# Other units for the steps of a batch in the cross-attention loop, and the swap of weight sides in three parts

## What was changed

Steps of a batch stand at other units of the loop, up to five units earlier (slots of batch i - 4 at unit 0 instead of 5, for example), and those of batch 12 that stood behind the loop are partly in it. The first activation of the shared expert's gate comes ahead of the swap, and the swap's six copies are called two by two between the last routing steps.

```diff
@@ -1663,32 +1663,29 @@
                         cross_shift_transposes(pe, i + 1)
                     if i + 2 < B:
                         cross_max_scores(pe, i + 2, u)
-                    if u == 0 and 0 <= i - 4 < LATE:
-                        route_logits(pe, i - 4)
-                    if u == 1 and 0 <= i - 2 < B:
-                        turn_values(i - 2)
+                    if u == 2 and 0 <= i - 2:
+                        turn_back(i - 2)
                     if u in (2, 4) and 0 <= i - 1 < B:
                         values(i - 1, u // 2 - 1)
                     if u == 6:
                         ctx_transposes(i)
-                    if u == 6 and 0 <= i - 2 < B:
-                        turn_back(i - 2)
-                    if (i, u) == (3, 1):
+                    if (i, u) == (3, 0):
                         route_counting(pe)
-                    if u == 4 and 0 <= i - 4 < LATE:
-                        route_rank(pe, i - 4)
-                    if u == 6 and 0 <= i - 3 < LATE:
+                    if u == 1 and 0 <= i - 3:
                         route_turn(pe, i - 3)
-            route_logits(pe, 12)
-            turn_values(B - 2)
+                    if u == 3 and 0 <= i - 3:
+                        route_logits(pe, i - 3)
+                    if u == 7 and 0 <= i - 1:
+                        turn_values(i - 1)
+                    if u == 7 and 0 <= i - 3:
+                        route_rank(pe, i - 3)
+            route_turn(pe, 13)
             values(B - 1, 0)
             values(B - 1, 1)
-            route_rank(pe, 12)
-            route_turn(pe, 13)
             route_logits(pe, 13)
             turn_back(B - 2)
+            route_rank(pe, 13)
             turn_values(B - 1)
-            route_rank(pe, 13)
             route_turn(pe, 14)
             turn_back(B - 1)
             route_logits(pe, 14)
@@ -1740,30 +1737,31 @@
                         query(4)
                     if u == 4 and i + 5 < B:
                         query(i + 5)
-                    if u == 7 and 0 <= i - 3 < LATE:
-                        route_keep_turned(act, i - 3)
                     if u == 7:
                         keep_values(i)
                     if u == 6 and 0 <= i - 1 < B:
                         keep_pv(i - 1)
-                    if u == 1 and 0 <= i - 4 < LATE:
-                        route_keep(act, i - 4)
-                    if u == 4 and 0 <= i - 3 < LATE:
+                    if u == 0 and 0 <= i - 3:
                         route_row(act, i - 3)
-            route_keep(act, 12)
+                    if u == 2 and 0 <= i - 3:
+                        route_keep_turned(act, i - 3)
+                    if u == 4 and 0 <= i - 3:
+                        route_keep(act, i - 3)
+            route_row(act, 13)
             keep_pv(B - 1)
-            route_row(act, 13)
             route_keep_turned(act, 13)
             route_keep(act, 13)
             route_exps(act, 0)
+            shared_gate(act, 0)
             route_row(act, 14)
+            swap_weights(act, 0)
             route_keep_turned(act, 14)
             route_keep(act, 14)
+            swap_weights(act, 1)
             route_row(act, 15)
             route_keep_turned(act, 15)
             route_keep(act, 15)
-            shared_gate(act, 0)
-            swap_weights(act)
+            swap_weights(act, 2)
             for n in range(EARLY):
                 shared_keep(act, n)
             route_exps(act, 1)
@@ -1803,33 +1801,30 @@
                 for u in range(XH):
                     if i + 2 < B:
                         cross_reduce_max(dve, i + 2, u)
-                    if i >= 3 and u in (0, 1, 3):
-                        ln_part(dve, i - 3, (0, 1, None, 2)[u])
-                    if u == 4 and 0 <= i - 2 < B:
+                    if i >= 2 and u in (4, 6, 7):
+                        ln_part(dve, i - 2, {4: 0, 6: 1, 7: 2}[u])
+                    if u == 1 and 0 <= i - 2:
                         normalised(i - 2)
-                    if u == 7 and 0 <= i - 2 < B:
+                    if u == 3 and 0 <= i - 2:
                         residual(i - 2)
-                    if (i, u) == (2, 3):
+                        next_stats(i - 2)
+                    if (i, u) == (2, 2):
                         count_masks(dve)
-                    if (i, u) == (3, 2):
+                    if (i, u) == (3, 0):
                         count_keep(dve)
-                    if u == 2 and 0 <= i - 4 < LATE:
-                        route_choose(dve, i - 4)
-                    if u == 5 and 0 <= i - 4 < LATE:
+                    if u == 5 and 0 <= i - 3:
+                        route_choose(dve, i - 3)
+                    if u == 0 and 0 <= i - 4:
                         route_slots(dve, i - 4)
-                    if u == 7 and 0 <= i - 2 < B:
-                        next_stats(i - 2)
-            route_choose(dve, 12)
-            ln_one(dve, B - 3)
+            route_slots(dve, 12)
             route_maxima(dve, 0)
             normalised(B - 2)
-            route_slots(dve, 12)
             residual(B - 2)
             next_stats(B - 2)
+            route_choose(dve, 13)
             ln_one(dve, B - 2)
-            route_choose(dve, 13)
+            route_slots(dve, 13)
             normalised(B - 1)
-            route_slots(dve, 13)
             residual(B - 1)
             next_stats(B - 1)
             ln_one(dve, B - 1)
@@ -2109,21 +2104,20 @@
                 nc.scalar.activation(routed[:, NS, 0:E], routed[:, NS, 0:E], ACT.Exp, bias=neg_top[:, NS:NS + 1])
             nc.scalar.activation(sig[:, lo:hi], routed[:, lo:hi, E], ACT.Exp, scale=-1.0).then_inc(S("route_exp"), 1)
 
-        def swap_weights(act):
+        def swap_weights(act, part):
 
             sides = up_res[:].rearrange("p (b k i) -> p b k i", k=4, i=I)
             aside = got_rows[:, 0:16, :].rearrange("p g (h i) -> p (g h) i", i=I)
             halves = [slice(32, 64), slice(0, 32)]
-            act.wait_ge(S("ld_up_res"), ended("ld_up_res") + 16 * 16)
-            act.wait_ge(S("xpv_done"), B)
-            for h in halves:
-                nc.scalar.copy(aside[:, h, :], sides[:, h, 1, :]).then_inc(S("sides_swapped"), 1)
+            if part == 0:
+                act.wait_ge(S("ld_up_res"), ended("ld_up_res") + 16 * 16)
+                act.wait_ge(S("xpv_done"), B)
             for n, h in enumerate(halves):
-                act.wait_ge(S("sides_swapped"), n + 1)
-                nc.scalar.copy(sides[:, h, 1, :], sides[:, h, 2, :]).then_inc(S("sides_swapped"), 1)
-            for n, h in enumerate(halves):
-                act.wait_ge(S("sides_swapped"), n + 3)
-                nc.scalar.copy(sides[:, h, 2, :], aside[:, h, :]).then_inc(S("sides_swapped"), 1)
+                if part:
+                    act.wait_ge(S("sides_swapped"), 2 * part + n - 1)
+                out, src = ((aside[:, h, :], sides[:, h, 1, :]), (sides[:, h, 1, :], sides[:, h, 2, :]),
+                            (sides[:, h, 2, :], aside[:, h, :]))[part]
+                nc.scalar.copy(out, src).then_inc(S("sides_swapped"), 1)
 
         def shared_gates(dve, n):
             lo, hi = EXP_PARTS[n]
```

## The computation

```python
x = x + attn(_layernorm(x), ...)                       # block-sparse self-attention, 32 heads
# cross-attention: 8 heads over the channels, keys = values = ctx_2048
qk  = jnp.einsum('bdm,bdn->bmn', qh, kh) * scale
sm  = jax.nn.softmax(qk, axis=-1)
ret = jnp.einsum('bmn,bcn->bcm', sm, vh)
x = x + ret
# experts
probs = jax.nn.softmax(router_logits, axis=-1)
topk_w, topk_idx = lax.top_k(probs, K)                 # K = 8 of E = 64, weights normalised
hdn = jax.nn.silu(x @ gw) * (x @ uw)                   # for each expert
acc = acc + c[:, None] * (hdn @ dw)
out = expert_out + jax.nn.sigmoid(x @ shared_expert_gate_w) * shared_out
```

## Where the time went without the edit

| | |
|---|---|
| time, median of 3 runs | 889.09 us (887.45 to 891.78) |
| the profiled execution: its own time, its span | 890.74 us, 888.9 us |
| PE busy | 818.3 us (92%) |
| DVE busy | 630.6 us (71%) |
| ACT busy | 519.6 us (58%) |
| POOL busy | 494.4 us (56%) |
| full batches of the cross loop, 484 to 505 us: DVE / PE / ACT / POOL busy | 18.91 / 18.12 / 13.80 / 16.38 of 21 us |
| 581 to 614 us (behind the loop): DVE / PE busy, granted clock | 20.29 / 23.31 of 33 us, 0.50 |
| max reductions L1543, 128 of them | 85.7 us busy, 9.4 us idle before them |

### One profiled run, no edit

The page is one execution under the profiler, slowest core; times in us unless marked ns, Lnnn a source line. Parts: engine busy times, 40 slices in busy tenths (PEclk is TensorE's granted clock), DMA queues, the critical chain, the costliest instruction groups (busy, mean ns, idle before and its releaser), DMA issues.

```text
span 888.9 us, 20049 instructions
## 1 busy us (share of the span) xinstructions
PE 818.3 (92%) x6317; PEld 644.1 (72%) x6317; DVE 630.6 (71%) x1858; ACT 519.6 (58%) x1101; POOL 494.4 (56%) x721
## 2 busy tenths in 40 slices
PE   4987999999999999997988888649999999999998
PEld 3766777777777777775665665427999999999665
DVE  6856687777878878778989998673382355555765
ACT  1432767676676666755766656464766665565321
POOL 3686667667566688510067777673000166666771
PEclk9995999999999999999999999856999999999899
DMA  6210111321222212136778885756788799999731
GB/s 163 70 32 4 53 54 53 89 86 55 61 85 62 87 51 62 25 89 155 208 222 265 251 251 173 249 176 213 213 239 248 223 309 308 321 316 320 236 112 52
DMA packets 126036, 138.65 MB, mean 156 GB/s; under 512 B 25318, under 2 KB 111910, under 8 KB 125934
## 3 DMA queue, kind: packets, MB, share of 16 engines
q1 hardware_dynamic: 89390, 81.79, 32.9%
q0 software_dynamic: 11520, 31.47, 11.1%
q10 hardware_dynamic: 25024, 24.12, 7.8%
HBM read 76.34 MB, written 60.83 MB: 154 GB/s over the span
## 4 chain that ended last, share of the span: by engine, by line
PE 68%; DVE 22%; issue 3%; DMA 2%; POOL 2%; ACT 1%; SPq 1%; DVEq 0%; ACTq 0%; POOLq 0%
PE bank L2397 6%; DVE xmax L1543 6%; PE bank L2422 6%; PE bank L2376 4%; PE bank L772 4%; PE bank L2218 3%; PE bank L774 3%; PE bank L2419 3%; PE bank L724 3%; PE bank L2394 3%; PE bank L801 3%; PE bank L713 2%; PE bank L805 2%; PE bank L2198 2%; PE bank L431 2%
## 5 line engine op out<-in xcount | busy, mean ns | idle before, releaser
L2587 POOL DMA_INDIRECT got_rows<-ys,slot_idx x120 | 115.5, 963 | 145.5 <-DMA ys<-xn 99.6
L962 ACT ACTIVATE probs<-bank 128x512 f32<-128x512 f32 x192 | 113.8, 604 | 85.2 <-PE bank L774 48.1
L1858 POOL DMA_INDIRECT xs<-xrow,slot_idx x120 | 115.8, 965 | 43.4 <-issue 28.9
L1710 ACT ACTIVATE probs<-bank 128x512 f32<-128x512 f32 x128 | 74.2, 596 | 44.1 <-PE bank L1610 42.8
L1543 DVE TENSOR_REDUCE xmax<-bank 128x2 f32<-128x512 f32 x128 | 85.7, 683 | 9.4 <-PE bank L1533 8.7
L772 PE MATMUL bank<-query,keys 128*128 128x256 f32 x256 | 82.5, 346 | 0.5 <-ACT probs L962 0.4
L1085 DVE TENSOR_REDUCE blockmax<-bank 128x32 f32<-128x512 f32 x96 | 63.2, 687 | 26.6 <-PE bank L724 26.6
L2672 DVE SCALAR_TENSOR_TENSOR X<-got_rows,left,X 128x256 f32<-128x256 f32 x120 | 57.9, 482 | 6.4 <-DVE X L2672 0.5
L1610 PE MATMUL bank<-query_x,keys_x 114*128 114x512 f32 x128 | 57.5, 455 | 2.8 <-DMA query_x<-xshift 2.3
L1533 PE MATMUL bank<-keys_x,query_x 112*128 112x256 f32 x256 | 56.1, 303 | 4.0 <-DVE xmax L1543 3.1
L2530 DVE TENSOR_TENSOR xrow<-owner,bank 128x256 f32<-128x256 f32 x60 | 25.3, 421 | 47.2 <-ACT owner L2477 30.0
(11 more groups left out here) (411 smaller groups left out, 2413.6 us busy)
## 6 DMA issues: line engine op xcount, KB each, us to landing
ys<-y_tile ACTq DMA_DIRECT2D x62, 256.0 KB
xs<-zero_b SPq DMA_DIRECT2D x16, 512.0 KB, 3.2
up_res<-in_w_up SPq DMA_DIRECT2D x16, 512.0 KB
ys<-xn ACTq DMA_DIRECT2D x30, 256.0 KB
keys_x<-key_rows_x SPq DMA_DIRECT2D x32, 192.0 KB
ctx_in<-in_ctx SPq DMA_DIRECT2D x32, 128.0 KB, 2.4
key_rows_x<-ctx_hi SPq DMA_DIRECT2D x256, 16.0 KB, 1.5
query_x<-xq_rows_hi SPq DMA_DIRECT2D x64, 64.0 KB
```

The costliest lines, as they stand in the source:

```text
L962: nc.scalar.activation(probs[:, u, :], SCORE[u % 2][:], ACT.Exp, scale=SCALE)\
L1710: nc.scalar.activation(probs4[b % 2][:, u, :], XSCORE[n % 2][:], ACT.Exp, scale=XSCALE)\
L1858: nc.gpsimd.indirect_dma_start(out=xs, out_offset=bass.IndirectOffsetOnAxis(ap=slot_idx[:, r, k:k + 1], axis=0), in_=xrow[r % XROW_RING], ...
L2587: nc.gpsimd.indirect_dma_start(out=got_rows[:, g % GOT_RING, :], out_offset=None, in_=ys[0:T * (E + 8 * r + 8), :], in_offset=bass.Indirec ...
```

## On the chip

Run time went up by 3.2%.

| | before | after |
|---|---|---|
| time, median | 890.13 us (887.45 to 891.78, 4 runs) | 919.15 us (918.05 to 920.82, 4 runs) |
| ratio to before, 95% interval | | 1.0319 (1.0284 to 1.0353) |
| the profiled execution: its own time, its span | 890.74 us, 888.9 us | 918.42 us, 916.6 us |
| first to last score of the cross loop (L1610) | 156.4 us | 188.7 us |
| last score to the first expert tile turned | 52.5 us | 50.9 us |

The stretches are from the starts of two rows in each trace: L1610 runs from 404.4 to 560.8 us before and from 403.3 to 592.0 us after, and the first turn of a tile starts at 613.37 and 642.95 us. The whole loss, and more, lies in the loop: 32.3 us. The tail gained 1.6 us and what follows 1.9 us; the loop started 1.1 us earlier.

The account below looks back on a forecast made before the run. The prediction took VectorE and TensorE to bind together where the change acts. It summed 889 + 9 + 1.5 - 2 to about 897 us and said 895, since VectorE may hide some of the gap; range 884 to 902.

Parts of the forecast that it names:

- Slower, since steps packed one unit apart starve VectorE in unit 3: Cross loop, slot_idx to the next awaited maximum: 3.5 us against 2.1 us of VectorE work, so 1.4 us idle; slower 0.58.
- 0.9 us more a batch, over ten full batches 9 us: Full batches i = 4 to 13: VectorE idles 1.4 us instead of 0.47, 9 us more in all.
- took 2 us off, since VectorE might hide some of the gap: Elsewhere in the batch VectorE may hide some of the gap: 895 us instead of about 897.
- 1 to 2 us more in i = 2 and 3: Loop batches i = 2 and 3, ahead of the full ones: 1 to 2 us more.
- The tail gains 2 us, 1 us of it from sends that start earlier and end TensorE's wait for a tile: Behind the loop: 1 us from the tail, 1 us from sends five units earlier, against TensorE's 1.1 us wait.
- The swap leaves the end but holds up batch 14's row: Tail: first swap copies, 3.68 us a pair, now stand between a row and its turn; logits 14 come hardly earlier.
- VectorE catches up and the time is 884 us: Loop keeps its pace, tail without routing batch 12 and swap gives 4 to 6 us: 884 us; faster 0.2.

## Looking back

### Why the prediction missed: the mechanism was there, its size was not

The kernel became 29 us slower (919.15 against 890.13 us), and all of it lies in the cross loop, which grew by 32.3 us. The main cause is the place of the first half of the values, 1.07 us of TensorE work, in unit 2, right behind steps that wait for VectorE. TensorE comes out of such a wait without a lead, does the values first, and VectorE, which sets the pace, has no maximum to take until the max scores behind them: its idle time ahead of the maxima went from 9.4 to 36.0 us. With the values moved to units 4 and 5 and all else as after, the idle time was 13.1 us and the kernel took 902.22 us. TensorE's clock, lowered behind the new waits, made the same stretch longer still and is 12.4 of the 32.3 us: with the waits filled with matmuls that nothing needs, the clock stayed at 1.00 in the full batches and the kernel took 906.99 us. At full clock a batch took 12.0 us with the values behind the waits and 10.9 us with them moved, a difference about as long as the values themselves.

With only the cross-attention steps moved, and the routing left, the kernel took 907.1 us with the values' first half in unit 2 and 897.03 us with it in unit 3. In the ten full batches this is 11.6 us, of which 6.5 us are idle time of VectorE and 5.1 us its busy time, mostly small operations that took longer beside one of GpSimd. So the pair shows the same cause, but less of it than its times suggest.

The loop by the starts of each batch's first score, in us (i counts the loop's batches; the rest of the loop, i = 0, 1 and 15, changed by less than 0.5 us from before to after):

| | before | after | after, waits filled | after, values at units 4 and 5 |
|---|---|---|---|---|
| i = 2 and 3 | 16.4 | 22.0 | 21.8 | 20.3 |
| i = 4 to 13 | 108.0 | 132.4 | 120.0 | 115.4 |
| i = 14 | 7.8 | 10.4 | 10.4 | 9.7 |

- "Slower, since steps packed one unit apart starve VectorE in unit 3": right. The prediction had 3.5 us from slot_idx to the maximum of unit 3, and 1.4 us of idle time. In a batch at full clock it was 3.4 us (526.17 to 529.60) and 1.45 us.
- "0.9 us more a batch, over ten full batches 9 us": this is the step that failed. They took 24.5 us more, 2.4 us each. With the waits filled and the clock at 1.00, 12.1 us of it were left, 1.2 us a batch, a little over the 0.9; the other 12.4 us are the clock's. The one batch that kept its full clock without filling took 12.0 us, as long as the filled ones. The prediction also took 2 us off, since VectorE might hide some of the gap; it hid none.
- The clock was missing from the prediction, a term put at nothing. Before, the granted clock was 1.00 through the full batches. After, TensorE waited for VectorE twice within 4 us, and was busy for 1.89 us of them; in the next 4 us, in which it was busy throughout, the clock was 0.57. This came back in nearly every batch, on the very stretch that VectorE waits for: the values took 1.84 us instead of 1.07, and the idle time was 2.69 us instead of 1.45. The Trainium skill ("TensorE: Matmul & The Clock Gate", A second HAM failure mode: psum-queue depth-cycling; HAM is its name for what sets the clock) describes a bf16 kernel that cycles through PSUM banks, in which "the PE micro-idles between MM groups frequently enough that HAM oscillates"; by that rule, the trace agrees, though its waits are for VectorE: the clock went down and up with idle times of 0.64 and 1.45 us a batch.
- "1 to 2 us more in i = 2 and 3": too little, it was 5.6 us. These were light before (7.8 and 8.7 us), for most of the routing began in 4; now it begins in 3, which took 12.9 us. The prediction took 4 for the first full batch and did not see that the batch of routing relieved from the tail is one more in the loop. It also put i = 14 at nothing, and that took 2.6 us more at clock 1.00; why was not tried.
- "The tail gains 2 us, 1 us of it from sends that start earlier and end TensorE's wait for a tile": too little, and its last part not for the reason given: 3.5 us came. The stretch from the last score to the first expert tile was 1.6 us shorter, and what follows 1.9 us. But with the new swap alone, and the last send no earlier against it, the wait for a tile was gone as well and what follows was as short (273.5 us against 275.6 before).
- "The swap leaves the end but holds up batch 14's row": right in effect. With the new swap alone the kernel took 891.83 us against 892.47, no difference that can be told; ScalarE waited 9.87 us for TensorE behind it, so its end had not held TensorE's next step.
- The other side, "VectorE catches up and the time is 884 us", did not come. VectorE has nearly 10 us of work in a batch, and what it could do meanwhile, the residual add, stands behind the awaited maximum in its order.

Open is how much of the loss comes from routing steps at their new units alone, which was not tried, since they need the layernorm that much earlier; why three full batches still lose clock when the values are moved (they took 12.4 to 13.2 us instead of 10.9); and what share TensorE's and VectorE's orders have in the 927.66 us that the kernel took with the turn back and the residual one unit later.

### What to carry to other kernels

Where two engines fed each other in this loop, it mattered less how many units lay between two dependent steps than what stood between the wait and the next thing that the pacing engine needs: try long work that nobody waits for behind that feed, not ahead of it. Add up the path from each wait to that feed, look at the clock that short repeated waits may cost on it, and ask of work that leaves a tail whether the loop that takes it has room: here 3.5 us came back for 32 us paid.

### What the runs showed of the hardware

After the change the granted clock fell in ten of the eleven batches from i = 3 to 13. In one of them (464.07 to 477.39 us) TensorE was busy for 10.89 of 13.32 us, and its longest single wait was 1.6 us. Matmuls that nothing reads, 1.3 us of them a batch from i = 4 on, kept the clock at 1.00 there and made the kernel 12 us faster.

A VectorE operation on 128x1 elements, 0.16 us elsewhere, took 0.62 us beside a tensor_tensor of GpSimd. From the timeline of after with the values at units 4 and 5:

```profile
474.92 0.73 POOL L1587 TENSOR_TENSOR ctx_lo<-xn,ctx_hi 128x256 fp32r<-128x256 f32 x1
...
475.06 0.62 DVE L320 SCALAR_TENSOR_TENSOR newton<-newton,mean_var 128x1 f32<-128x1 f32 x1
```

The kernel before has the same pair once (GpSimd at 516.80, VectorE at 516.95 us) and after does not; VectorE's busy time from i = 4 to 13 is 97.3 us before and 97.8 after, so it is no part of that difference. With only the cross-attention steps moved it came in six batches, and VectorE's busy time was 101.0 us; with the values one unit later as well it did not come, and it was 95.9.
